# Filter taps loaded once per shift and spread by one-hot products, parameters read as rows, and start-up loads re-ordered

**Profiler page.** The page is one execution under the profiler, slowest core; times in us unless marked ns, Lnnn a source line. Parts: engine busy times, 40 slices in busy tenths (PEclk is TensorE's granted clock), DMA queues, the critical chain, the costliest instruction groups (busy, mean ns, idle before and its releaser), DMA issues.

```text
span 556.5 us, 7756 instructions; the slowest of 8 cores (547.5 to 556.5 us)
## 1 busy us (share of the span) xinstructions
PE 497.0 (89%) x2954; PEld 434.3 (78%) x2954; DVE 331.4 (60%) x732; ACT 226.9 (41%) x389; POOL 147.6 (27%) x239
## 2 busy tenths in 40 slices
PE   0069797987989999999999999897999999999996
PEld 0037496977768887898999999887688888999996
DVE  2823457899342248989654567896532267665564
ACT  0210234365331005575575443284330025775663
POOL 3303036458324001020260043566251001200000
PEclk9997799999999999999999999999999999999998
DMA  6633281000110112101050110000110000010102
GB/s 167 151 90 122 77 297 75 1 1 1 31 49 5 39 58 74 59 1 39 9 197 8 45 39 1 1 1 9 44 28 5 1 0 2 1 39 0 39 1 77
DMA packets 21808, 26.21 MB, mean 47 GB/s; under 512 B 10280, under 2 KB 11032, under 8 KB 21772
## 3 DMA queue, kind: packets, MB, share of 16 engines
q1 hardware_dynamic: 12796, 17.29, 9.8%
q10 hardware_dynamic: 8976, 8.42, 5.3%
HBM read 19.14 MB, written 4.90 MB: 43 GB/s over the span
## 4 chain that ended last, share of the span: by engine, by line
PE 68%; DVE 14%; DMA 10%; ACTq 3%; ACT 2%; issue 1%; SPq 1%; POOL 0%; DVEq 0%
PE psum L1525 60%; PE psum L1800 7%; DMA reg_a<-in_w1T 3%; DMA reg_a<-in_w2T 3%; DMA x<-filter_scratch 3%; ACTq L823 2%; DVE reg_f_r L400 1%; DVE reg_y L1091 1%; DVE reg_a_r L1325 1%; DVE reg_a L1264 1%; DVE reg_y L1248 1%; DVE reg_f_r L1405 1%; DVE reg_m_r L1325 1%; ACT reg_a L794 1%; DVE reg_y L1273 1%
## 5 line engine op out<-in xcount | busy, mean ns | idle before, releaser
L1405 DVE TENSOR_TENSOR reg_f_r<-psum,reg_f_r 117x512 fp32r<-117x512 f32 x90 | 62.0, 690 | 61.5 <-ACT reg_f_r L794 61.5
L794 ACT ACTIVATE reg_f_r<-psum 117x512 fp32r<-117x512 f32 x90 | 53.6, 598 | 57.4 <-PE psum L1800 56.8
L1525 PEld LDWEIGHTS psum<-op_dn,reg_y 128*128 128x128 f32 x512 | 67.0, 191 | 6.1 <-DVE reg_y L1439 0.7
L1525 PE MATMUL psum<-reg_a_r,reg_f_r 128*128 128x392 f32 x264 | 64.1, 342 | 4.2 <-DVE reg_a_r L1325 2.8
L1525 PE MATMUL psum<-op_dn,reg_y 128*128 128x117 f32 (+5 forms) x512 | 66.6, 272 | 0.0
L1525 PE MATMUL psum<-reg_f_r,op_up 119*128 119x512 f32 x192 | 60.0, 421 | 0.8 <-DVE reg_f_r L1405 0.8
L969 ACT ACTIVATE reg_y<-psum 128x512 f32<-128x512 f32 x90 | 53.8, 597 | 16.7 <-PE psum L1525 9.6
L1800 PE MATMUL psum<-ident,reg_a 128*117 128x128 f32 x360 | 55.8, 279 | 0.2
L1525 PEld LDWEIGHTS psum<-reg_a_r,reg_f_r 128*128 128x128 f32 x264 | 47.6, 188 | 5.7 <-issue 4.4
L1800 PEld LDWEIGHTS psum<-ident,reg_a 128*117 128x117 f32 x360 | 45.5, 182 | 1.6 <-DVE x L1420 1.0
L1525 PE MATMUL psum<-w_2T_hl,reg_y_r 128*128 128x512 f32 x128 | 43.3, 396 | 0.0
(11 more groups left out here) (199 smaller groups left out, 990.3 us busy)
## 6 DMA issues: line engine op xcount, KB each, us to landing
xin<-in_x SPq DMA_DIRECT2D x8, 512.0 KB, 4.3
reg_a<-in_x_turned SPq DMA_DIRECT2D x4, 1024.0 KB, 7.3
out<-x SPq DMA_DIRECT2D x16, 256.0 KB
reg_a<-in_proj ACTq DMA_DIRECT2D x1, 1024.0 KB, 9.5
reg_a<-in_w1T ACTq DMA_DIRECT2D x1, 1024.0 KB, 17.5
reg_y<-in_pwT ACTq DMA_DIRECT2D x1, 1024.0 KB, 21.8
w_k<-in_wk ACTq DMA_DIRECT2D x1, 1024.0 KB, 11.6
w_q<-in_wq ACTq DMA_DIRECT2D x1, 1024.0 KB, 16.3
```

The lines of the kernel that those rows point to most:

```text
L794: return act.activation(out_, in_, ACT.Copy, scale=scale)
L1405: dve.tensor_tensor(win_lo[0:WIN_N, s % 2, :], psum[0:WIN_N, 4 + s % 2, :], win_hi[0:WIN_N, s % 2, :].bitcast(F32), ALU.subtract).then_inc ...
L1525: return pe.matmul(out_, lhsT, rhs, start=start, stop=stop, **kw)
```

**Old kernel.**

| | before |
|---|---|
| time, median of 3 | 559.59 us |
| the profiled execution: time | 558.58 us |
| the profiled execution: span of the slowest core | 556.5 us |
| spans of the 8 cores | 547.5 to 556.5 us |
| TensorE busy, share of the span | 497.0 us, 89% |
| VectorE / ScalarE / GpSimd busy | 331.4 / 226.9 / 147.6 us |
| highest transfer rate of a slice of the span | 297 GB/s |
| packets of the ScalarE queue, moved | 8976, 8.42 MB |
| packets under 512 B, of all | 10280 of 21808 |

**Computes.**

```python
# layer 0, on g = group_norm(x): agent attention
a = adaptive_avg_pool(g, 7)                  # 49 agents, re-read as 512 channels of 7x7
a = conv3x3_depthwise(a, dw_w) + dw_b        # 'SAME', one filter per channel
a = (a - bn_mean) * rsqrt(bn_var + 1e-5) * bn_gamma + bn_beta
a = conv1x1(relu(a), pw_w) + pw_b
agg = softmax(a @ k.T * scale) @ v           # k, v, q: linear maps of the tokens
enh = softmax(q @ a.T * scale) @ agg
x_out = enh @ proj_w.T + proj_b
x = x + relu(x_out @ enh1_w.T + enh1_b) @ enh2_w.T + enh2_b + x_out

# layer 1, on group_norm(x): 12-tap filters, separable
y = upsample2(group_norm(x), up_filter) * 4 + bias
y = clip(leaky_relu(y, 0.2) * sqrt(2), -256, 256)
x = x + downsample2(y, down_filter)
```

**Change tried.** The taps of each of the four shifts (rows and columns of the wide and the strip windows) are loaded once, on 9, 13, 11 and 10 partitions, by four loads on the ScalarE queue, and TensorE spreads them over the window's partitions by products with one-hot matrices that GpSimd makes from the identity. The parameters are loaded as rows (32 partitions of 128) and turned by one transpose. ScalarE issues proj and w1T once the third of four x tiles is there, then the depthwise weights, the taps and pwT. VectorE makes the filter operators ahead of the depthwise convolution. TensorE computes the first two `proj_w1` parts whole, one on each side of the mix and the spreading, and `pointwise` goes through its k parts in the outer loop, with the wait for GpSimd's channels ahead of the last.

```diff
@@ SyncE
-            sp.dma_start(filt_dram, fzero).then_inc(f_store, 16)
-            sp.wait_ge(f_store, 16)
-            for j, f in enumerate((up_f, down_f)):
-                sp.dma_start(filt_dram[j:j + 1, 16:16 + TAPS], row(f)).then_inc(f_store, 16)
-            sp.wait_ge(f_store, 48)
-            def load_taps(row_of, col_of, rows, cols_):
-                for j in range(2):
-                    for dst, m, steps in ((row_of[j], rows, [[2, rows + EDGE], [0, cols_ + EDGE], [1, 2 * rows]]),
-                                          (col_of[j], cols_, [[0, rows + EDGE], [2, cols_ + EDGE], [1, 2 * cols_]])):
-                        sp.dma_start(dst, bass.AP(tensor=filt_dram.tensor, offset=FILT * j + 18 - 2 * m, ap=steps)).then_inc(f_load, 16)
-            load_taps(frow, fcol, MR, MC)
             mix_bounce(0)
-            load_taps(strip_row, strip_col, SR, SC)
             agent_bounce(0, first=True)
@@ GpSimd
+            for kind, (n, rows, cols_) in enumerate(((WH, WH, WW), (WW, WH, WW), (SH, SH, SW), (SW, SH, SW))):
+                pick = tap_pick[kind].rearrange("p (a b) -> p a b", a=rows)
+                one = ident[0:n, 0:n].rearrange("p (a b) -> p a b", **({"b": 1} if kind % 2 == 0 else {"a": 1}))
+                ins = pool.tensor_copy(pick, one.broadcast_to([n, rows, cols_]))
+            ins.then_inc(picks_made, 1)
@@ ScalarE
-            act.dma_start(tapw[:], dw_w.rearrange("(t p) k -> p t k", p=P)).then_inc(par_load, 16)
+            act.wait_ge(zero_made, 1)
+            act.dma_start(filt_dram, fzero).then_inc(f_store, 16)
             for j, v in enumerate((dw_b, bn_g, bn_b, bn_m, bn_v, pw_b, enh1_b, proj_b)):
-                act.dma_start(par[:, j, :], cols(v)).then_inc(par_load, 16)
+                act.dma_start(par_rows[CT * j:CT * j + CT, :], v.rearrange("(t p) -> t p", p=P)).then_inc(par_load, 16)
+            act.wait_ge(f_store, 16)
+            for j, f in enumerate((up_f, down_f)):
+                act.dma_start(filt_dram[j:j + 1, 16:16 + TAPS], row(f)).then_inc(f_store, 16)
+            def load_taps():
+                for at, n, m in TAP_PARTS:
+                    act.dma_start(tap_rows[0:n, at:at + 4 * m].rearrange("p (j k) -> p j k", j=2),
+                                  bass.AP(tensor=filt_dram.tensor, offset=18 - 2 * m, ap=[[2, n], [FILT, 2], [1, 2 * m]])).then_inc(f_load, 16)
...
-            act.wait_ge(x_loaded[CT - 1], 16)
-            load((pw_in, proj, p1_load), (p1_in, w1T, p1_load), (w_pwT, pwT, pw_load))
+            act.wait_ge(x_loaded[CT - 2], 16)
+            load((pw_in, proj, p1_load), (p1_in, w1T, p1_load))
+            act.dma_start(tapw[:], dw_w.rearrange("(t p) k -> p t k", p=P)).then_inc(dw_load, 16)
+            act.wait_ge(f_store, 48)
+            load_taps()
+            load((w_pwT, pwT, pw_load))
@@ VectorE
             mix_copy(0, 7)
-            dve.wait_ge(par_load, 16 * 9)
+            dve.wait_ge(par_turned, 1)
+            dve.tensor_copy(par[:].rearrange("p j t -> p (j t)"), psum[:, 6, 2 * P:2 * P + 8 * CT]).then_inc(par_ready, 1)
+            dve.wait_ge(par_ready, 1)
...
+            dve.wait_ge(f_spread, 1)
+            dve.tensor_copy(tap_all[:, 0:STRIP_TAPS], psum[0:WIN_N, 5, 0:STRIP_TAPS])
+            link(dve.tensor_copy(tap_all[0:SWIN_N, STRIP_TAPS:TAP_N], psum[0:SWIN_N, 5, STRIP_TAPS:TAP_N]))
+            dve.wait_ge(strip_setup, 1)
+            # def product and its six calls, moved here from behind the convolution
             dve.wait_ge(mix_loaded, 16)
...
-            dve.wait_ge(f_load, 16 * 8)
-            dve.wait_ge(strip_setup, 1)
-            # def product and its six calls
             pwo_copy(0, 5, first=True)
@@ TensorE, pointwise
-                for o in range(CT):
-                    for k in range(CT):
+                for k in range(CT):
+                    if i == 0 and k == CT - 1:
+                        pe.wait_ge(conv_last, 1)
+                    for o in range(CT):
                         ins = mm(psum[:, bank, AG * o:AG * o + AG], w_pwT[:, k, P * o:P * o + P],
-                                 conv[:, k].rearrange("p i j -> p (i j)"), k == 0, k == CT - 1)
+                                 conv[:, k].rearrange("p i j -> p (i j)"), (k, o) == (0, 0), k == CT - 1, skip_group_check=True)
@@ TensorE, start
             pe.wait_ge(pool_setup, 1)
+            pe.wait_ge(par_load, 16 * 8)
+            pe.transpose(psum[:, 6, 2 * P:2 * P + 8 * CT], par_rows, ident[0:8 * CT, 0:8 * CT]).then_inc(par_turned, 1)
             group_stats(0, 4, range(CT), stat_ready, gstat_ready)
+            def spread_taps():
+                pe.wait_ge(f_load, 16 * 4)
+                pe.wait_ge(picks_made, 1)
+                for kind, (at, n, m) in enumerate(TAP_PARTS):
+                    ins = mm(psum[0:tap_pick[kind].shape[1], 5, at:at + 4 * m], tap_pick[kind],
+                             tap_rows[0:n, at:at + 4 * m], True, True)
+                ins.then_inc(f_spread, 1)
             pe.wait_ge(p1_load, 32)
-            proj_w1(0, (0,))
+            proj_w1(0)
             mix(0, 7)
-            proj_w1(0, range(1, CT))
+            spread_taps()
             proj_w1(1)
-            pe.wait_ge(par_load, 16 * 9)
+            pe.wait_ge(par_ready, 1)
             # the product of w1 and proj_b (32 matmuls), as before
-            proj_w1(2, range(0, 2))
-            pe.wait_ge(conv_last, 1)
+            proj_w1(2)
             pointwise(0, 5)
             # the two transposes of the down filter, as before
-            proj_w1(2, range(2, CT))
             proj_w1(3)
```

More of the change, by code:

```diff
@@ L65 @@
 BAND_N = (EDGE + H) * WW
+TAP_PARTS = ((0, WH, MR), (4 * MR, WW, MC), (4 * MR + 4 * MC, SH, SR), (4 * MR + 4 * MC + 4 * SR, SW, SC))
+TAP_N = 4 * (MR + MC + SR + SC)
+STRIP_TAPS = 4 * (MR + MC)
 RIGHT_ROWS, BOTTOM_COLS = SR * RIGHT_N + EDGE, SR * BOTTOM_N + EDGE
@@ L288, in build @@
         fzero = x2[0:2, 1, HALF:HALF + FILT]
+        par_rows = x2[0:8 * CT, 2, 2 * P:3 * P]
         op_full = x2[0:WIN_N + 2, 0, HALF:HALF + 2 * PT_N].rearrange("p (k s) -> p k s", k=2)
@@ L296, in build, with tap_part @@
         strip_dn_made = x2[:, 2, PT_N:PT_N + SWIN_N]
[L297 to L300, removed]
+        tap_rows = x2[0:WW, 3, P:P + TAP_N]
+        tap_all = x2[0:WIN_N, 3, 0:TAP_N]
+        def tap_part(kind, j):
+            at, _, m = TAP_PARTS[kind]
+            return tap_all[0:(WIN_N, WIN_N, SWIN_N, SWIN_N)[kind], at + 2 * m * j:at + 2 * m * j + 2 * m]
+        tap_pick = [x2[0:n, 3, at:at + m] for n, at, m in
+                    ((WH, 2 * P, WIN_N), (WW, 3 * P, WIN_N), (SH, HALF + 2 * P, SWIN_N), (SW, HALF + 3 * P, SWIN_N))]
+        frow, fcol, strip_row, strip_col = [[tap_part(kind, j) for j in range(2)] for kind in range(4)]
         psum = ctx.enter_context(nc.psum_tensor("psum", [P, 8, HALF], F32))
-        par_load, row_load = sem("par_load"), sem("row_load")
+        par_load, dw_load, row_load = sem("par_load"), sem("dw_load"), sem("row_load")
+        zero_made, par_turned, par_ready = sem("zero_made"), sem("par_turned"), sem("par_ready")
         p1_load, kq_load, v_load, proj_load, w2_load = [sem(n) for n in ("p1_load", "kq_load", "v_load", "proj_load", "w2_load")]
-        f_store, f_load = sem("f_store"), sem("f_load")
+        f_store, f_load, f_spread = sem("f_store"), sem("f_load"), sem("f_spread")
+        picks_made = sem("picks_made")
         pool_setup = sem("pool_setup")
@@ L578, in link @@
                     carry(pool, 0)
+            pool.memset(fzero, 0.0).then_inc(zero_made, 1)
             pool.memset(ident[:], 0.0)
@@ L586, in _ @@
                 pool.memset(t[:], 0.0)
-            pool.memset(at_in, 0.0)
-            link(pool.memset(fzero, 0.0))
+            link(pool.memset(at_in, 0.0))
             for i, (r0, r1) in enumerate(WIN):
@@ L1124, in g_rest @@
                     .then_inc(g_low, 1)
-            dve.wait_ge(pool_setup, 1)
             for t in range(CT):
@@ L1132, in _ @@
             link(ins)
+            dve.wait_ge(pool_setup, 1)
             a3 = pooled.rearrange("p t i j -> p t (i j)")
@@ L1177, in _ @@
             link(dve.tensor_tensor(tapb[:], nt1, par[:, 2, :], ALU.add))
+            dve.wait_ge(dw_load, 16)
             dve.tensor_tensor(tapw[:], tapw[:], ny.rearrange("p (t o) -> p t o", o=1).broadcast_to([P, CT, 9]),
@@ L1180, in _, with product @@
             dve.wait_ge(v_tap, 1)
+            dve.wait_ge(f_spread, 1)
+            dve.tensor_copy(tap_all[:, 0:STRIP_TAPS], psum[0:WIN_N, 5, 0:STRIP_TAPS])
+            link(dve.tensor_copy(tap_all[0:SWIN_N, STRIP_TAPS:TAP_N], psum[0:SWIN_N, 5, STRIP_TAPS:TAP_N]))
+            dve.wait_ge(strip_setup, 1)
+            def product(dst, row_of, col_of, rows, cols_, gain):
+                n = row_of.shape[0]
+                return dve.scalar_tensor_tensor(
+                    dst.rearrange("p (r s) -> p r s", r=2 * rows),
+                    row_of.rearrange("p (r o) -> p r o", o=1).broadcast_to([n, 2 * rows, 2 * cols_]), gain,
```

(7 more changed lines are left out.)

**After the run.** The edit saved 1.6% of the run time.

The kernel takes 551.46 us (median of 4 runs, 550.52 to 552.14) against 559.59 us before: a ratio of 0.9842, 95% interval 0.981 to 0.9873. It is faster by 8.1 us, about half of the forecast 16.5 us, and lies 0.5 us above the upper end of the forecast range, 536 to 551 us.

The account below looks back on a forecast made before the run. The prediction took transfer waits to bound the first 66 us: 12.5 + 5 + 2 = 19.5 us at most, less about 1 for added work and 2 for eight cores' fetching, a gain of 16.5 us to 543 us, range 536 to 551.

Parts of the forecast that it names:

- The direction and the place: First 66 us of the first image, where TensorE mostly waits for transfers: a gain of 16.5 us, chance of faster 0.94.
- the size of the transfers' gain: Start-up loads: x lands near 9, proj and w1T near 17, and the mix comes some 12 to 13 us earlier.
- the mix 12.5 us earlier: Start of the first image: normalised means done near 21.5 instead of 26.4, the mix some 12 to 13 us earlier.
- x complete near 9 us: Load of x: competing with little, its 2 MB take 7 us at 297 GB/s; it had landed by 14.0.
- w1T near 17 us: Weight loads: proj and w1T land near 17 instead of 33.1.
- the bounce and the convolution: Between mix and pointwise: both keep their length, so pointwise starts near 36.5 instead of 49.57.
- 5 of the product's 7.0 us: Pointwise product: three of four k steps no longer wait for the last channels, so about 5 us fall away.
- everything after them follows relative to them: From the agents' transposes on: all later work, with later loads such as w2T, shifts along with them.
- The sum: Up to the agents' transposes: 12.5 + 5 + 2 = 19.5 us at most, a gain of 16.5 us after deductions.
- took 2 off: Start-up loads: 2 us deducted from the gain because eight cores fetch the same weights in a shorter time.
- this term: Agents' store: its gap of 2.4 us after the pointwise matmuls, behind late taps, goes; counted as 2 us.
- The way to slower: Taps land near 48 behind a w1T still at 33.1; convolution starts 5 us later, 563 us; slower has chance 0.03.

**Why half of the forecast gain came.**

The main cause of the measured gain, 559.6 to 551.5 us, is that the start-up transfers no longer consist of thousands of short pieces, and in the new order both halves of that are needed. With the eight parameter loads put back as columns (one element in each partition) the kernel took 558.9 us, 7.4 us more than after; with the eight spread tap loads (onto 117 and 110 partitions) put back, 562.9 us, 11.4 us more; with both, 568.5 us, so that the new order with the old loads is 1.5% slower than the kernel before. With the parameters alone loaded as rows in the kernel before it took 556.3 us against 560.7, about half of the gain. No run had the short tap loads in the old order, so how the other half divides between them and the new order is not shown.

**The direction and the place were right.** The prediction put the gain into the first 66 us, ahead of the agents' transposes, and saw it in the parameter columns and the spread taps: the transposes came 11.4 us earlier on the slowest core, and putting either back lost the gain but for 0.7 us at most. The columns cost as it read them: three issues of ScalarE's queue took 8.2 us in the run that had them back, and on the slowest cores w1T went out 4.9 us later and was used 6.5 us later. The Trainium skill, in "DMA: Bandwidth & Descriptors", section "Rules for kernel authors", says that a strided last dimension becomes one descriptor per element; the trace agrees, with 8976 packets on the ScalarE queue before and 4997 after, where eight loads of 512 elements became rows.

**The first failed step is the size of the transfers' gain.** The prediction had the mix 12.5 us earlier; it was copied 9.2 us earlier (28.00 instead of 37.17). It had x complete near 9 us, by dividing its 2 MB by the best rate of a slice, 297 GB/s; x was complete at 12.35 us, against 14.01 before. It put w1T near 17 us; w1T landed at 21.36. In the first ten microseconds the core received 198 GB/s, while each of the eight cores fetched its own 2 MB of x. The parameter columns had not held x up: with them put back it was complete at 11.3 to 12.9 us over the cores, and at 11.3 to 13.5 without them. They had held up the issue of w1T behind it. And the mix did not follow x and the means, as the prediction had it: the means were done at 24.75 us, but TensorE makes a part of w1·proj ahead of the mix, could start on it only when w1T had landed, and began the mix at 26.89 us instead of the predicted 22.

**The second is that TensorE became the chain.** The prediction carried the bounce and the convolution over with their old length to a pointwise product near 36.5 us, and let 5 of the product's 7.0 us fall away because three of its four k steps no longer wait. From the landing of w1T to the end of the pointwise product TensorE then worked without a pause for 25.00 us. It came to the pointwise product at 42.71, 1.7 us after the convolution had ended, behind a part of w1·proj that took 6.68 us at a granted clock that was 0.54 from 35 to 40 us, where the part before it had taken 3.7; and all 3.67 us of the product were still to be done. It ended at 46.4 instead of 38.5 us. The product did become 3.3 us shorter, but not by the new order, and that part of the gain is luck: before, it ran at a granted clock of 0.51, and now at 0.98; on a core of the kernel before that ran it at 0.98 in the old order it took 3.69 us. Moving that part of w1·proj behind the product changed nothing (551.7 us): TensorE then waited 3.67 us, and the product took 7.03 at a granted clock of 0.50.

**The third is "everything after them follows relative to them".** From the agents' transposes to the end the slowest core took 490.8 us before and 494.2 after. Before, parts of w1·proj filled the wait for the agents' bounce; after, less of it is left behind the pointwise product, TensorE stands idle for 4.24 us there, the granted clock is 0.50 in the window from 55 to 60 us, its lower level of 1.2 GHz, and the 32 folding products take 7.07 us instead of 3.80. With five unused products in the gap the clock stayed at 1.00, the folding took 3.80 us and the kernel 548.95 us: 2.5 of the 8.4 us that are missing of the forecast 16.5. The Trainium skill, in "TensorE: Matmul & The Clock Gate", section "HAM oscillation — how this bites in real kernels", describes a wait for data that lets the clock fall, so that the work behind it starts slow; the trace agrees, with 0.50 behind the wait and 1.00 where it was filled.

**The sum.** The prediction had the transposes 18.5 us earlier and took 2 off. On the slowest cores they came 11.4 us earlier (65.67 to 54.29): 9.2 by the earlier mix, less 2.3 for the longer way from there to the start of the pointwise product, 3.3 by the product's clock, 2.0 because the agents' store no longer waits behind late taps (this term came out as predicted), less 0.8 for the longer way from that store to the transposes. Behind the transposes 3.4 were given back: 8.0 us, the difference of the spans (556.5 and 548.5).

**The way to slower** that the prediction named, a w1T as late as before and the convolution behind late taps, at 563 us, did not come. With the spread loads put back the time was close to it, by another wait: the convolution began at 45.6 instead of 33.97 us, and the time was 562.9 us, but w1T was not late. The taps did come late there, at 39.8, and yet what the convolution waited for last was the mix's bounce, whose store had taken 14.61 us for 98 KB, begun while the taps were loading.

What stays open: why pieces of 32 to 64 bytes that all read one small region of DRAM take so long, and why a store on another queue was held while they were under way. No run separated the number of the pieces from the region that they read. Also open is why w1T, once issued, was under way for 10.0 to 17.5 us over the cores before and for 9.6 to 12.1 after; with the parameters alone as rows it was still 9.3 to 15.5.

**What to carry to other kernels.**

Count the pieces of the loads at the start, not their bytes: eight loads of 2 KB in four-byte pieces held a queue long enough to delay megabytes of weights by 5 us, and a short row load with a transpose, or one load and a one-hot product, replaces them for 0.28 us of transpose or 0.97 us of one-hot products on TensorE. When such a wait goes, look at what the freed engine meets next: size a transfer by the rate that a core got in that stretch while all cores were loading, not by the best slice, and count the work of the engine that would now be the chain. And where TensorE filled a wait with useful work, keep something in it, or the work behind the wait may run at the lower clock, as the folding did here.

**What the runs showed of the hardware.**

A set of loads in short pieces on one queue held up a store on the other. With the spread taps put back, the mix's store was on its way from 28.70 to 43.31 us on core 1, and the windows of that core show the DMA engines nearly idle for the first part of it (columns: window, us, busy time and count of PE, PEld, DVE, ACT, POOL, then the granted clock, the DMA share and GB/s):

```profile
30.00:36.00 6.00, 6.00 (x38) 4.63 (x37) 1.98 (x12) 0.00 (x0) 0.00 (x0) 0.92 0.06 13
36.00:42.00 6.00, 4.28 (x8) 1.43 (x6) 1.27 (x6) 0.00 (x0) 0.00 (x0) 0.80 0.24 87
```

A mean share of 0.06 and 13 GB/s was no sign of a free path: the store waited all the same.

And the clock fell while TensorE was busy without a gap. In the kernel after, core 1:

```profile
30.00:35.00 5.00, 5.00 (x31) 3.62 (x29) 4.53 (x25) 0.70 (x2) 1.18 (x3) 1.00 0.14 28
35.00:40.00 5.00, 5.00 (x14) 2.93 (x14) 4.69 (x25) 0.38 (x1) 3.90 (x15) 0.54 0.93 254
```

From 35 to 40 us it was 0.54 with 5.00 of 5.00 us busy, after 32 products of one column each that had taken 4.01 us. On the other seven cores it was 0.66 to 0.84 in the same window, with TensorE as busy. No run took these products out, so that they caused the fall is not shown.
